# Statistics of the first normalisation: from VectorE inside the sort to accumulating activations on ScalarE

## The chip, the cores and the metric

The kernel runs on one core of one Trainium2 chip. The metric is the time of one execution on the device in microseconds. The profiles show the same core: TensorE (PE, with its weight loads PEld), VectorE (DVE), ScalarE (ACT), GpSimd (POOL) and the queue of SyncE (SP), which issues most transfers.

## What is computed

A graph layer with attention over edges, followed by a mixture of dense layers, for 6250 nodes of 256 features and 200,000 edges, all in fp32. Cut to what matters here:

```
h = (x - mean(x)) / sqrt(var(x) + 1e-5)               # first normalisation, per node over 256 features
q, k, v = split((h @ W_qkv).reshape(6250, 8, 96), 3)   # 8 heads of 32
scores = sum(q[src] * k[dst]) / sqrt(32)               # one per edge and head
att = segment softmax of scores over src, weighted sum of v[dst]
pre = layer_norm(att @ W_o + h)
out = layer_norm(gelu(pre @ W_i) @ W_out2 + pre)
x = x + out
x = x + shared_mlp(norm(x)) + top-2-of-4 experts(norm(x))
```

## The kernel before, in words

The kernel has three parts, one behind the other: `build_order`, `build_attention`, `build_dense`. The change is in `build_order` alone.

`build_order` does two things at once. The first is a bitonic sort of the edges by source node: 128 partitions x 2048 keys, 18 steps. It runs on VectorE. `compare` (L198) writes the minimum and the maximum of two halves into the other of two buffers; the steps k = 1 to 11 stay within a partition and need no other engine. After step 11 two scalings by `order_signs` hand over the two halves of the keys (`x_done`). From step 12 on, TensorE transposes the keys (`x_to_y`, L356, and `y_to_x`, L364), ScalarE copies each transposed block out of PSUM (`land`, L394), and VectorE compares again.

The second is the first normalisation and the projection to q, k and v. The node rows are loaded by seven transfers into `h`, 49 blocks of 128 nodes (`S.BLK` = 49). The mean and the variance of each node come from VectorE: behind step k = 5 it waits for the rows and runs 49 `bn_stats` (L252) and 49 `bn_aggr` (L255). GpSimd makes of them `rstd` = (var + 1e-5)^-0.5 and `shift` = -mean x rstd (L176 to L182). ScalarE applies them block by block (`norm`, L397), TensorE transposes the block and multiplies it by the weights, ScalarE copies q, k and v out of PSUM, and SP stores them. 21 blocks are projected in one run; the others follow in fours, one group after the transposes of each step from 12 to 18.

Each engine works through its own list in order. On TensorE the projections of the first 21 blocks stand ahead of the transposes of step 12:

```
for t in range(projected_after(FREE)):
    project(t)
for k in range(FREE + 1, TOP + 1):
    for a in range(2):
        x_to_y(k, a)
```

On ScalarE the list begins with the fills of `attT` and `denT` with zeros (L423, L424), then the waits for `scaled` and `measured`, the first `norm`s, the 21 projections, and the copies of step 12.

SP issues the loads first and then waits, block by block, for `q_taken` and `kv_taken` to store. GpSimd builds constants at the start, computes `rstd` and `shift`, and has nothing further to do in this part. The ordering ends with small tables; when they are stored, the attention begins.

Of the kernel before, what the change touches and what calls it, by code (L numbers as in the profile page):

```python
# [5 lines left out]
F32, BF16, I32 = mybir.dt.float32, mybir.dt.bfloat16, mybir.dt.int32  # L6
ALU, ACT, AX = mybir.AluOpType, mybir.ActivationFunctionType, mybir.AxisListType
# [35 lines left out]
def build_order(nc, S, K, x, src, dst, w_qkv):  # L43
# [10 lines left out]
    P, D, L, T, SL, TOP = S.P, S.D, S.L, S.RT, S.SL, S.BITS  # L54
# [8 lines left out]
    CH = 8  # L63
# [3 lines left out]
    with ExitStack() as ctx:  # L67
        def sb(name, shape, dt):
            return ctx.enter_context(nc.sbuf_tensor(f"order_{name}", shape, dt))
# [4 lines left out]
        def sem(name):  # L74
            return K.stack.enter_context(nc.semaphore(f"order_{name}"))
# [23 lines left out]

        w_sb = sb("w_qkv", [P, 2, 3 * D], F32)  # L100
        h = K.big[:].rearrange("p (t n) -> p t n", n=D)
        stats = sb("stats", [P, S.BLK, 6], F32)
        mv = sb("mv", [P, S.BLK, 2], F32)
        rstd = sb("rstd", [P, S.BLK], F32)
        shift = sb("shift", [P, S.BLK], F32)
        minus_half = sb("minus_half", [P, S.BLK], F32)
# [12 lines left out]
        src_in, dst_in, w_in, x_in = sem("src_in"), sem("dst_in"), sem("w_in"), sem("x_in")  # L119
# [4 lines left out]
        nodes_turned, nodes_ok, firsts = sem("nodes_turned"), sem("nodes_ok"), sem("firsts")  # L124
        slots_out, nodes_out = sem("slots_out"), sem("nodes_out")
        flags, flags_out = sem("flags"), sem("flags_out")
        measured, scaled = sem("measured"), sem("scaled")
        normed, hT_turned, hT_ok = sem("normed"), sem("hT_turned"), sem("hT_ok")
        q_ready, kv_ready, q_taken, kv_taken = sem("q_ready"), sem("kv_ready"), sem("q_taken"), sem("kv_taken")
        h_stored, zeros_out = sem("h_stored"), sem("zeros_out")  # L130
# [12 lines left out]
        def rows_of(t):  # L143
            return P if t < S.BLK - 1 else S.TAIL
# [5 lines left out]
        @block.gpsimd  # L150
        def _(pool):
            nc.gpsimd.memset(src_i[:, S.EC - 1:S.EC], S.LOW).then_inc(filled, 1)
            nc.gpsimd.memset(dst_i[:, S.EC - 1:S.EC], S.LOW).then_inc(filled, 1)
            nc.gpsimd.memset(zeros[:], 0.0).then_inc(zeroed, 1)
            nc.gpsimd.iota(part[:], pattern=[[0, 1]], base=P, channel_multiplier=1).then_inc(const, 1)
            nc.gpsimd.iota(node_key[:], pattern=[[P, S.BLK]], base=0, channel_multiplier=1).then_inc(const, 1)
            nc.gpsimd.memset(no_node[:], 0.0).then_inc(const, 1)
            pool.wait_ge(const, 3)
            nc.gpsimd.affine_select(out=no_node[:], in_=no_node[:], compare_op=ALU.is_gt, fill=S.LAST_KEY, base=S.V,
                                    pattern=[[-P, S.BLK]], channel_multiplier=-1).then_inc(const, 1)  # L160
            nc.gpsimd.memset(none[:], -1.0).then_inc(const, 1)
            nc.gpsimd.memset(h[:, S.BLK - 1, :], 0.0).then_inc(filled, 1)
            nc.gpsimd.memset(minus_half[:], -0.5).then_inc(ident_ok, 1)
            nc.gpsimd.iota(K.iota_i[:], pattern=[[1, P]], base=0, channel_multiplier=0).then_inc(ident_ok, 1)
            nc.gpsimd.memset(K.ident[:], 0.0).then_inc(ident_ok, 1)
            nc.gpsimd.memset(K.spreader[:], 0.0).then_inc(ident_ok, 1)
            pool.wait_ge(ident_ok, 4)
            nc.gpsimd.affine_select(out=K.ident[:], in_=K.ident[:], compare_op=ALU.not_equal, fill=1.0, base=0,
                                    pattern=[[-1, P]], channel_multiplier=1).then_inc(ident_ok, 1)
            nc.gpsimd.tensor_copy(K.iota_f[:], K.iota_i[:]).then_inc(ident_ok, 1)  # L170
            spread = K.spreader[:].rearrange("h (a b) -> h a b", b=S.HD)
            nc.gpsimd.affine_select(out=spread, in_=spread, compare_op=ALU.not_equal, fill=1.0, base=0,
                                    pattern=[[-1, S.H], [0, S.HD]], channel_multiplier=1).then_inc(ident_ok, 1)
            pool.wait_ge(ident_ok, 7)
            pool.wait_ge(measured, S.BLK)
            nc.gpsimd.tensor_single_scalar(rstd[:], mv[:, :, 1], 1e-5, ALU.add).then_inc(scaled, 1)  # L176
            pool.wait_ge(scaled, 1)
            nc.gpsimd.tensor_tensor(rstd[:], rstd[:], minus_half[:], ALU.pow).then_inc(scaled, 1)
            pool.wait_ge(scaled, 2)
            nc.gpsimd.tensor_tensor(shift[:], rstd[:], mv[:, :, 0], ALU.mult).then_inc(scaled, 1)  # L180
            pool.wait_ge(scaled, 3)
            nc.gpsimd.tensor_single_scalar(shift[:], shift[:], -1.0, ALU.mult).then_inc(scaled, 1)  # L182
            pool.wait_ge(scaled, 4)

        @block.vector
        def _(dve):
            n = [0]

            def then(ins):
                n[0] += 1  # L190
                ins.then_inc(step, 1)
                dve.wait_ge(step, n[0])
# [46 lines left out]
            for k in range(1, FREE + 1):  # L239
                for j in reversed(range(k)):  # L240
                    compare(xs[now], xs[1 - now], x_bit(j), 0, L)
                    now = 1 - now
                if k < FREE - 1:
                    scale_where_differ(xs[now], x_bit(k), x_bit(k + 1))
                elif k == FREE - 1:
                    low, high = sides(xs[now], x_bit(k), 0, L)
                    scale(low, even)
                    then(scale(high, odd))
                if k == 5:
                    dve.wait_ge(x_in, 16 * ((S.BLK - 1) // CH + 1))  # L250
                    for t in range(S.BLK):
                        last = nc.vector.bn_stats(stats[:, t, :], h[:, t, :])  # L252
                    then(last)
                    for t in range(S.BLK):
                        nc.vector.bn_aggr(mv[:, t, :], stats[:, t, :]).then_inc(measured, 1)  # L255
            assert now == 0
            for a in range(2):
                half = xs[0][:, a * HALF:(a + 1) * HALF]
# [128 lines left out]
        @block.scalar  # L387
        def _(act):
            at = [0]

            def land(out, a, b):
                at[0] += 1
                act.wait_ge(turned, at[0])
                nc.scalar.activation(out, turn_ps[a][b][:], ACT.Copy).then_inc(landed, 1)  # L394

            def norm(t):
                nc.scalar.activation(h[:, t, :], h[:, t, :], ACT.Identity, bias=shift[:, t:t + 1],  # L397
                                     scale=rstd[:, t:t + 1]).then_inc(normed, 1)

            def take_h(t):  # L400
                n = rows_of(t)
                act.wait_ge(hT_turned, t + 1)
                if t >= 2:
                    act.wait_ge(kv_ready, t - 1)
                nc.scalar.activation(hT[:, t % 2, :, 0:n], hT_ps[:, :, 0:n], ACT.Copy).then_inc(hT_ok, 1)

            def project(t):
                n, b = rows_of(t), t % SB
                if t + 1 < S.BLK:
                    take_h(t + 1)  # L410
                if t + 2 < S.BLK:
                    norm(t + 2)
                act.wait_ge(q_ready, t + 1)
                if t >= SB:
                    act.wait_ge(stored[b], 32 * (t // SB))
                nc.scalar.activation(qkv[0:n, b, 0:D], q_ps[0:n, :], ACT.Copy,
                                     scale=float(S.HD) ** -0.5).then_inc(q_taken, 1)
                act.wait_ge(kv_ready, t + 1)
                nc.scalar.activation(qkv[0:n, b, D:3 * D], kv_ps[0:n, :], ACT.Copy).then_inc(kv_taken, 1)

            act.wait_ge(zeroed, 1)
            nothing = zeros[:, 0:1].unsqueeze(2)
            nc.scalar.activation(K.attT[:], nothing.to_broadcast([P, 2, S.V + P]), ACT.Copy).then_inc(later, 1)  # L423
            nc.scalar.activation(K.denT[:], zeros[0:S.H, 0:1].to_broadcast([S.H, S.V + P]), ACT.Copy).then_inc(later, 1)  # L424
            act.wait_ge(scaled, 4)
            act.wait_ge(measured, S.BLK)
            norm(0)
            norm(1)
            take_h(0)
# [3 lines that stand above are left out]
                y = ys[0][:].rearrange("p (h b l c) -> p h b l c", h=2, b=2, l=4)  # L433
                x_ = xs[0][:].rearrange("p (h b c l) -> p h b l c", h=2, b=2, l=4)
                for v in (y, x_):
                    for a in range(2):
                        for b in range(2):
                            land(v[:, a, b], a, b)
                for t in range(projected_after(k - 1), projected_after(k)):
                    project(t)  # L440
            act.wait_ge(later, 2)
# [1100 lines left out]
```

## Time and profile before

| | |
|---|---|
| median of 3 runs | 3950.26 us (3942.21 to 3953.42) |
| the profiled execution | 3943.9 us |
| its span, first to last instruction | 3942.1 us |
| ordering / attention / dense part, about | 0 to 513 / 513 to 2900 / 2900 to 3942 us |
| mean granted clock of TensorE | 0.88 of full speed |

The times of the profile are in us from the start of the span. In a row of a timeline the first number is the start, the second the time until the end of the last instruction of the row; rows of one kind are merged and their number stands behind the x. What stands in brackets is the idle time of the engine just before and what ended it. In a row of waits: who waited for what, then the sum in us, the number of times and the longest. In a row of windows each engine has its busy time and its number of instructions.

### The profile page before, as it was taken

To read this page: it belongs to the slowest core of one execution; us is meant where nothing else is said; L and a number is where in the kernel's file an instruction comes from. 1 tells how busy PE (TensorE), PEld (TensorE's weight loads), DVE (VectorE), ACT (ScalarE), POOL (GpSimd) and SP (SyncE) were. 2 spreads that over 40 slices of the span, in tenths; PEclk is the share of its full clock that TensorE was granted. 3 is DMA by queue.
4 is the path that set the end of the run, shared out by engine and by line. 5 is a ranking of instruction groups with operands and counts; after the bars stand their busy time and mean duration, and the time that the engine had idled before them with its cause. 6 is when DMAs were issued, how large, how long until landed. Compare 5 with 4: busy or idle time off the path is not lost. (4 is left out here: it accounts for less than half of the span.)

```text
span 3942.1 us, 71458 instructions
## 1 busy us (share of the span) xinstructions
PE 2884.9 (73%) x15113; PEld 2243.4 (57%) x15113; DVE 3198.6 (81%) x6531; ACT 2036.2 (52%) x8383; POOL 1887.4 (48%) x1919
## 2 busy tenths in 40 slices
PE   1464347777777777777777777777758888988887
PEld 1453335655555555555555556565546676767676
DVE  9999968998999999999999999999955656565554
ACT  2232236666666666666666666666632222222222
POOL 1000057777777777777777777777720000000000
PEclk9766669899999989998899998989968899989899
DMA  3211156666666666666666666666640000000000
GB/s 104 92 62 50 43 165 196 193 196 196 194 195 194 196 196 196 195 196 195 196 196 196 196 196 193 194 196 196 198 109 15 23 19 20 21 18 21 18 21 11
DMA packets 315324, 523.29 MB, mean 133 GB/s; under 512 B 97969, under 2 KB 192290, under 8 KB 314934
## 3 DMA queue, kind: packets, MB, share of 16 engines
q0 software_dynamic: 144800, 409.84, 36.1%
q1 hardware_dynamic: 170262, 111.13, 9.8%
q14 instruction: 242, 1.98, 0.2%
q8 instruction: 20, 0.33, 0.0%
HBM read 551.96 MB, written 33.57 MB: 149 GB/s over the span
## 5 line engine op out<-in xcount | busy, mean ns | idle before, releaser
L660 POOL DMA_INDIRECT big<-kv_rows,att_idx x1810 | 1818.2, 1005 | 988.6 <-issue 517.6
L789 PE MATMUL att_sums_ps<-att_onehot,att_ev 128*128 128x128 f32 x7240 | 1104.0, 305 | 0.5
L789 PEld LDWEIGHTS att_sums_ps<-att_onehot,att_ev 128*128 128x128 f32 x7240 | 966.7, 211 | 41.9 <-issue 11.7
L868 ACT ACTIVATE att_ev<-big,att_e_act 128x32 f32<-128x32 f32 x2896 | 653.3, 308 | 34.9 <-PE att_sums_ps L792 20.2
L734 DVE TENSOR_TENSOR att_prod<-big,att_q_ps 128x1280 f32<-128x1280 f32 x362 | 534.3, 1476 | 57.3 <-DMA big<-kv_rows,att_idx 42.0
L740 DVE TENSOR_REDUCE att_raw<-att_prod 128x40 f32<-128x1280 f32 x362 | 537.7, 1485 | 0.0
L1141 POOL TENSOR_TENSOR mlp_rstd<-mlp_var,mlp_minus_half 125x2 f32<-125x2 f32 x75 | 51.9, 692 | 947.7 <-DVE mlp_var L1179 947.7
L704 DVE TENSOR_TENSOR att_ev<-big,att_e_ps 128x512 f32<-128x512 f32 x724 | 488.1, 674 | 12.4 <-issue 11.1
L837 PE MATMUL att_max_ps<-ident,att_rowmax 128*16 128x128 f32 x362 | 107.0, 296 | 388.2 <-DVE att_rowmax L753 388.1
L837 PEld LDWEIGHTS att_max_ps<-ident,att_rowmax 128*16 128x16 f32 x362 | 33.8, 93 | 518.4 <-issue 494.9
L810 PE MATMUL att_q_ps<-att_q,att_hotT 128*128 128x256 f32 x724 | 287.4, 483 | 1.0 <-ACT att_hotT L877 1.0
L1350 PE MATMUL mlp_mm_ps<-mlp_preT,mlp_w_i 128*128 128x250 f32 x800 | 236.7, 463 | 55.6 <-ACT mlp_inter L1452 27.3
L819 PE MATMUL att_hot_ps<-att_fade,att_half_spread 16*128 16x2 f32 x724 | 138.2, 258 | 176.7 <-ACT att_hotT L877 142.8
L1212 DVE TENSOR_TENSOR mlp_z<-mlp_yb_ps,mlp_pre 125x512 f32<-125x512 f32 x25 | 17.3, 692 | 291.4 <-PE mlp_yb_ps L1359 291.4
L1350 PEld LDWEIGHTS mlp_mm_ps<-mlp_preT,mlp_w_i 128*128 128x128 f32 x800 | 188.4, 241 | 102.2 <-ACT mlp_inter L1452 35.8
L897 ACT ACTIVATE attT<-attT,att_new_att,att_fadeT x724 | 234.7, 371 | 0.0
L819 PEld LDWEIGHTS att_hot_ps<-att_fade,att_half_spread 16*128 16x128 f32 x724 | 119.3, 204 | 197.8 <-issue 137.9
L926 ACT ACTIVATE att_fade<-att_half_mask,att_drop 16x2 f32<-16x2 f32 x362 | 106.6, 294 | 184.2 <-DVE att_drop L769 183.1
L763 DVE TENSOR_TENSOR_SCAN att_upto<-att_flags,att_upto,att_max_ps 16x128 f32<-16x128 f32 x362 | 169.4, 468 | 35.8 <-PE att_max_ps L837 34.7
L1359 PE MATMUL mlp_yb_ps<-mlp_w,mlp_inter 128*125 128x256 f32 x800 | 179.2, 382 | 17.3 <-ACT mlp_inter L1452 17.3
L201 DVE TENSOR_TENSOR order_x<-order_x 128x512 f32<-128x512 f32 (+1 forms) x197 | 175.2, 889 | 9.0 <-DVE order_x L205 1.3
L810 PEld LDWEIGHTS att_q_ps<-att_q,att_hotT 128*128 128x128 f32 x724 | 122.0, 212 | 93.8 <-issue 91.6
(197 smaller groups left out, 4765.6 us busy)
## 6 DMA issues: line engine op xcount, KB each, us to landing
att_q<-q_rows SPq DMA_DIRECT2D x362, 128.0 KB, 3.4
big<-kv_rows,att_idx POOLq DMA_INDIRECT x1810
kv_rows<-order_qkv SPq DMA_DIRECT2D x48, 256.0 KB, 2.0
mlp_h<-h_rows SPq DMA_DIRECT2D x25, 250.0 KB
mlp_xr<-in_x_dram SPq DMA_DIRECT2D x25, 250.0 KB
out_dram<-mlp_res SPq DMA_DIRECT2D x25, 250.0 KB
big<-in_x_dram SPq DMA_DIRECT2D x6, 1024.0 KB
q_rows<-order_qkv SPq DMA_DIRECT2D x48, 128.0 KB, 1.7
```

The lines of the kernel that those rows point to most:

```text
L201: nc.vector.tensor_tensor(b0, a0, a1, ALU.min)
L660: pool.indirect_dma_start(out=kv[b][:, j, :], out_offset=None, in_=K.kv_dram, in_offset=bass.IndirectOffsetOnAxis(ap=idx[:, u, j:j + 1], a ...
L704: nc.vector.tensor_tensor(ev[u % 2][:, slots].rearrange("p s (h c) -> p s h c", h=H), kv[b][:, slots, D:2 * D].rearrange("p s (h c) -> p s ...
L734: nc.vector.tensor_tensor(prod[:], kv[b][:, :, 0:D], q_ps[u % 2][:].unsqueeze(1).to_broadcast([P, SL, D]), ALU.mult).then_inc(multiplied, 1)
L740: nc.vector.tensor_reduce(raw[:].rearrange("p s h -> p (s h)"), prod[:].rearrange("p s (h c) -> p (s h) c", h=H), AX.X, ALU.add)\
L789: nc.tensor.matmul(att_ps[u % 2][:, k, :], ev[u % 2][:, j, k * P:(k + 1) * P], onehot[:, u, :], start=j == 0, stop=j == SL - 1)
L810: nc.tensor.matmul(q_ps[u % 2][:], hotT[:], q[u][:], start=True, stop=True).then_inc(expanded, 1)
L819: nc.tensor.matmul(fade_ps, half_spread[:], fade[:, b, :], start=True, stop=True).then_inc(spread, 1)
L868: last = nc.scalar.activation(ev[u % 2][:, j, h * S.HD:(h + 1) * S.HD], kv[b][:, j, D + h * S.HD:D + (h + 1) * S.HD], ACT.Copy, scale=e_ac ...
L897: nc.scalar.activation(K.attT[:, k, bass.ds(n0, 1)], K.attT[:, k, bass.ds(n0, 1)], ACT.Identity, bias=new_att[:, k:k + 1], scale=fadeT[:, ...
L1350: last = nc.tensor.matmul(mm_ps[m % 2][:, i, 0:N], w_i[:, k, c * P:(c + 1) * P], preT[:, k, :], start=k == 0, stop=k == 1)
L1359: last = nc.tensor.matmul(yb_ps[:, j, :], inter[:, c, j * TN:(j + 1) * TN], w_2[:, c, :], start=c == 0, stop=c == FC - 1)
```

## The change

The statistics are made by ScalarE. A first pass over the 49 blocks is a copy into a scrap buffer whose accumulator output is the sum of each node's features; one small activation turns the sums into `centre` = -mean; a second pass is a square of (x + centre), whose accumulator output is the sum of the squared distances. The fills of `attT` and `denT` stay on ScalarE and now stand behind these passes. GpSimd has three operations in place of four. VectorE's part goes. Two scrap buffers take turns, and the waits on `summed` keep an instruction from writing one that is still in use.

```
-        stats = sb("stats", [P, S.BLK, 6], F32)
-        mv = sb("mv", [P, S.BLK, 2], F32)
+        mean = sb("mean", [P, S.BLK], F32)
+        centre = sb("centre", [P, S.BLK], F32)
+        square_sum = sb("square_sum", [P, S.BLK], F32)
+        scrap = sb("scrap", [P, 2, D], F32)
...
-            pool.wait_ge(measured, S.BLK)
-            nc.gpsimd.tensor_single_scalar(rstd[:], mv[:, :, 1], 1e-5, ALU.add).then_inc(scaled, 1)
+            pool.wait_ge(measured, 2)
+            nc.gpsimd.tensor_scalar(rstd[:], square_sum[:], 1.0 / D, 1e-5, ALU.mult, ALU.add).then_inc(scaled, 1)
             pool.wait_ge(scaled, 1)
             nc.gpsimd.tensor_tensor(rstd[:], rstd[:], minus_half[:], ALU.pow).then_inc(scaled, 1)
             pool.wait_ge(scaled, 2)
-            nc.gpsimd.tensor_tensor(shift[:], rstd[:], mv[:, :, 0], ALU.mult).then_inc(scaled, 1)
-            pool.wait_ge(scaled, 3)
-            nc.gpsimd.tensor_single_scalar(shift[:], shift[:], -1.0, ALU.mult).then_inc(scaled, 1)
-            pool.wait_ge(scaled, 4)
+            nc.gpsimd.tensor_tensor(shift[:], rstd[:], centre[:], ALU.mult).then_inc(scaled, 1)
...
-                if k == 5:
-                    dve.wait_ge(x_in, 16 * ((S.BLK - 1) // CH + 1))
-                    for t in range(S.BLK):
-                        last = nc.vector.bn_stats(stats[:, t, :], h[:, t, :])
-                    then(last)
-                    for t in range(S.BLK):
-                        nc.vector.bn_aggr(mv[:, t, :], stats[:, t, :]).then_inc(measured, 1)
...
+            act.wait_ge(x_in, 16 * ((S.BLK - 1) // CH + 1))
+            for t in range(S.BLK):
+                if t >= 2:
+                    act.wait_ge(summed, t - 1)
+                nc.scalar.activation(scrap[:, t % 2, :], h[:, t, :], ACT.Copy, accum_out=mean[:, t:t + 1])\
+                    .then_inc(summed, 1)
+            act.wait_ge(summed, S.BLK)
+            nc.scalar.activation(centre[:], mean[:], ACT.Copy, scale=-1.0 / D).then_inc(measured, 1)
+            act.wait_ge(measured, 1)
+            for t in range(S.BLK):
+                act.wait_ge(summed, S.BLK + t - 1)
+                nc.scalar.activation(scrap[:, t % 2, :], h[:, t, :], ACT.Square, bias=centre[:, t:t + 1],
+                                     accum_out=square_sum[:, t:t + 1]).then_inc(summed, 1)
+            act.wait_ge(summed, 2 * S.BLK)
+            act.sem_inc(measured, 1)
             act.wait_ge(zeroed, 1)
             nothing = zeros[:, 0:1].unsqueeze(2)
...
-            act.wait_ge(scaled, 4)
-            act.wait_ge(measured, S.BLK)
+            act.wait_ge(scaled, 3)
             norm(0)
             norm(1)
             take_h(0)
```

## Rows read from the trace of the kernel before

**Rows 1.** The page, busy time of each engine.

```profile
PE 2884.9 (73%) x15113; PEld 2243.4 (57%) x15113; DVE 3198.6 (81%) x6531; ACT 2036.2 (52%) x8383; POOL 1887.4 (48%) x1919
```

**Rows 2.** Windows of 50 us in the sort, ahead of step 12.

```profile
50.00:100.00 50.00, 16.05 (x73) 13.61 (x74) 49.45 (x128) 9.25 (x22) 11.73 (x4) 1.00 0.09 33
...
150.00:200.00 50.00, 1.98 (x9) 1.98 (x10) 47.91 (x43) 0.60 (x1) 0.00 (x0) 0.50 0.00 0
```

**Rows 3.** Timeline of VectorE around the statistics.

```profile
50.18 0.76 DVE L205 TENSOR_SCALAR order_x<-order_x 128x512 f32<-128x512 f32 x2
50.97 16.11 DVE L252 BATCH_NORM_STATS2 order_stats<-big 128x6 f32<-128x256 f32 x49
67.11 3.33 DVE L255 BATCH_NORM_AGGREGATE order_mv<-order_stats 128x2 f32<-128x6 f32 x49
70.36 1.19 DVE L201 TENSOR_TENSOR order_x<-order_x 128x1024 f32<-128x1024 f32 x1
```

**Rows 4.** Timeline of GpSimd, all that it runs between 17 and 180.

```profile
70.63 1.15 POOL L176 TENSOR_SCALAR order_rstd<-order_mv 128x49 f32<-128x49 f32 x1 [66.61 <-DVE order_mv L255]
71.86 8.93 POOL L178 TENSOR_TENSOR order_rstd<-order_rstd,order_minus_half 128x49 f32<-128x49 f32 x1
80.87 0.43 POOL L180 TENSOR_TENSOR order_shift<-order_rstd,order_mv 128x49 f32<-128x49 f32 x1
81.39 1.22 POOL L182 TENSOR_SCALAR order_shift<-order_shift 128x49 f32<-128x49 f32 x1
```

**Rows 5.** Timeline of ScalarE: fills, first norms, a copy and a norm.

```profile
2.08 10.83 ACT L423 ACTIVATE attT<-order_zeros 128x12756 f32<-128x12756 f32 x1
...
12.82 5.50 ACT L424 ACTIVATE denT<-order_zeros 8x6378 f32<-8x6378 f32 x1
...
82.64 1.09 ACT L397 ACTIVATE big<-big,order_shift,order_rstd 128x256 f32<-128x256 f32 x2 [64.33 <-POOL order_shift L182]
...
89.39 0.38 ACT L405 ACTIVATE order_hT<-order_hT_ps 128x256 f32<-128x256 f32 x1
89.65 0.60 ACT L397 ACTIVATE big<-big,order_shift,order_rstd 128x256 f32<-128x256 f32 x1
```

**Rows 6.** Timeline of TensorE: last projection of the run, first transposes.

```profile
143.19 1.89 PE L347 MATMUL order_kv_ps<-order_w_qkv,order_hT 128*128 128x256 f32 x8
198.02 3.69 PE L356 MATMUL order_turn_ps<-ident,order_x 128*128 128x128 f32 x16 [52.95 <-DVE order_x L205]
```

**Rows 7.** The three longest waits of VectorE, 198 to 513.

```profile
DVE order_flag L311 <- DMA order_tile_rows<-node_table: 9.9, 1, 9.9
DVE order_y L201 <- ACT order_y L394: 2.0, 1, 2.0
DVE local L318 <- PE order_first_ps L384: 1.3, 1, 1.3
```

**Rows 8.** Timeline of VectorE, the attention's first operation.

```profile
513.23 0.06 DVE L685 MEMSET att_pad_bias<- 128x1 f32 x1 [1.33 <-PEq L67]
```

**Rows 9.** Windows of 1 us (last number GB/s), the weights' issue, us to landing.

```profile
27.00:28.00 1.00, 0.00 (x0) 0.00 (x0) 0.93 (x4) 0.00 (x0) 0.00 (x0) 1.00 0.80 259
28.00:29.00 1.00, 0.00 (x0) 0.00 (x0) 1.00 (x2) 0.00 (x0) 0.00 (x0) 1.00 0.19 71
...
19.80 2.06 SPq L457 DMA_DIRECT2D order_w_qkv<-in_L_gnn_W_qkv_dram  x1
...
order_w_qkv<-in_L_gnn_W_qkv_dram SPq DMA_DIRECT2D x1, 768.0 KB, 10.6
```

**Rows 10.** Groups of ScalarE by shape: the norm, and a small one.

```profile
L862 ACT ACTIVATE att_e_act<-att_shifted 128x8 f32<-128x8 f32 x362 | 69.6, 192 | 0.0
...
L397 ACT ACTIVATE big<-big,order_shift,order_rstd 128x256 f32<-128x256 f32 x49 | 29.2, 598 | 64.3 <-POOL order_shift L182 64.3
```

**Rows 11.** Groups of VectorE by shape, 90 to 140 and then 150 to 190.

```profile
L201 DVE TENSOR_TENSOR order_x<-order_x 128x1024 f32<-128x1024 f32 x21 | 25.7, 1225 | 0.7
...
L201 DVE TENSOR_TENSOR order_x<-order_x 128x1024 f32<-128x1024 f32 x16 | 19.6, 1225 | 0.5
```

More of the change, by code:

```diff
@@ L126, in build_order @@
         flags, flags_out = sem("flags"), sem("flags_out")
-        measured, scaled = sem("measured"), sem("scaled")
+        summed, measured, scaled = sem("summed"), sem("measured"), sem("scaled")
         normed, hT_turned, hT_ok = sem("normed"), sem("hT_turned"), sem("hT_ok")
```

## The prediction, made before the changed kernel was run

> **What bounds the kernel now.** I read the busy table first: VectorE is busy 81% of the span, ScalarE 52% [rows 1]. Such a share is a mean over stages, so I went to the windows of the sort, where the change is. There VectorE works 49.45 of 50 us between 50 and 100 us and 47.91 of 50 between 150 and 200, while ScalarE works 9.25 and 0.60 [rows 2]. The sort is VectorE's chain alone. The timeline of VectorE shows the statistics inside that chain without a gap: the scalings of step k = 5 start at 50.18, the 49 `bn_stats` at 50.97, the 49 `bn_aggr` at 67.11, the next compare at 70.36 [rows 3]. Everything VectorE does from there to the first transposes waits for VectorE.
>
> Who consumes the statistics? GpSimd turns them into `rstd` and `shift`, four operations up to 82.61 [rows 4]. ScalarE then normalises and serves the projection of 21 blocks of nodes; its first `norm` is at 82.64 [rows 5]. TensorE ends those projections at 143.19 + 1.89 = 145.08 and then waits 52.95 us for VectorE's half of the sort, to start the first transposes at 198.02 [rows 6]. So the statistics are wanted far earlier than the path needs them, and the path is VectorE's.
>
> After 198 the two engines alternate. In the whole stretch to the end of the ordering VectorE waits for others only 9.9 us for the row table's transfer, 2.0 us for ScalarE's first copies and 1.3 us for TensorE at the very end; no other wait is longer [rows 7]. These waits are all counted from work that VectorE itself finished a moment before, so a VectorE that is early moves them all early. The attention and the dense part come behind the ordering, block by block: the first operation of the attention on VectorE is at 513.23 [rows 8]. They see none of this change.
>
> **What the change takes away.** The 49 + 49 statistics instructions on VectorE, and a wait for the input rows at k = 5 that cost nothing. The gap that closes runs from 50.97 to 70.36: 19.39 us, which is 16.11 for the first group plus 3.33 for the second less a little overlap [rows 3]. That is the gain, if nothing else becomes late.
>
> **What it adds on ScalarE.** Its order is now: wait for the node rows; 49 copies that accumulate a sum; one small scaling; 49 squares that accumulate; the two fills of `attT` and `denT`; the first `norm`. The fills ran from 2.08 to 18.32 before, 16.24 us, waiting for nothing [rows 5]. Now they stand behind the statistics.
>
> Start. The DMA rate falls from 259 to 71 GB/s between the windows at 27 and 28 us, and the weights, issued behind the rows at 19.80, land 10.6 us after, at 30.4 [rows 9]. The rows are there between 25 and 30.4; I take 28.
>
> Price of an accumulating activation. The trace has none. From below: a 128x256 copy is followed after 0.26 us by the next instruction (89.39 to 89.65), and two `norm`s with two operands take 1.09 us together, 0.49 apart [rows 5]. From above: no overlap at all, 598 ns for a `norm` and 192 ns, the smallest SBUF to SBUF activation, for a read-out of the accumulator as an instruction of its own [rows 10], plus 0.09 us from one operation to its dependent one (GpSimd ends at 81.30 and starts at 81.39 [rows 4]): 0.88 us. I take a plain copy at 0.30 and a square with one operand at 0.40, inside the 0.26 to 0.49, and add 0.2 for the read-out: 0.5 and 0.6 us. The waits on `summed` look two instructions back, so with two scrap buffers they should be met when they are reached. Sum: 49 x 0.5 + 49 x 0.6 = 53.9 us, with 0.6 for the small scaling and its two waits 54.5. Bounds: 98 x 0.26 = 25.5 and 98 x 0.88 = 86.2.
>
> Then: statistics end at 28 + 54.5 = 82.5. GpSimd has one operation less; the other three, 1.15 + 8.93 + 0.43 with small gaps [rows 4], end near 93.3, hidden under the fills, which end at 82.5 + 16.2 = 98.7. First `norm` at 98.7 against 82.64: the projections move 16.1 us later, to 145.08 + 16.1 = 161.2 on TensorE. Behind ScalarE's waits stand only its own fills and projections. SP's stores of q and kv wait for `q_taken` and `kv_taken` and start 16 us later; nothing else stands in its queue there. GpSimd has nothing behind `scaled` until the attention.
>
> Deadline. VectorE hands over its half at 198.02 - 19.39 = 178.6. TensorE is free at 161.2, so there are 17.4 us to spare. In other terms the first `norm` may be as late as 82.64 + (178.6 - 145.1) = 116.1, the statistics may end at 116.1 - 16.2 = 99.9 and each of the 98 may cost (99.9 - 28.6) / 98 = 0.73 us. Costed at nothing, then, are the statistics, hidden under VectorE's compares from 28 to 178; without that cover each costs its time in full.
>
> **A rule that speaks against it.** VectorE needs 19.4 us for the statistics and ScalarE by my sum 54.5, nearly three times as much [rows 3, 5]. The Trainium skill ("ScalarE: Activation LUTs", Rules for kernel authors) says to use VectorE and not ScalarE for adds and multiplies, as it is up to about 3 times faster per element in bf16. Three times 19.4 would by that page be an estimate of 58 us in place of 54.5; the sum would come out the same, as the limit is 71.3. By that rule the work is in the wrong place, and by these rows it still has the room.
>
> **Other side effects.** ScalarE's reads beside the sort could slow VectorE. They don't: a compare's 1225 ns mean is the same between 90 and 140 us, where ScalarE is at work, and between 150 and 190, where it is idle [rows 11]. Nothing for that. TensorE's clock is granted at half (the 1.2 GHz level) from 150 to 200, after it went idle, so the first transposes run low [rows 2, 6]. With a pause of 17 us in place of 53 I expect the same. Were it high there, VectorE's 2.0 us wait [rows 7] would shrink by about 1 us, half of it.
>
> **The sum.** The profiled execution took 3943.9 us. 3943.9 - 19.4 = 3924.5. It lies 6.4 us below the median of the runs, 3950.3, whose spread is 3942 to 3953. For the median I forecast 3950.3 - 19.4 = 3930.9 us, 0.49% faster.
>
> **Rivals.**
> A. As above: ScalarE's work fits, the gap closes in full. 3930.9, alone from 3923 to 3939. Chance 0.80.
> B. ScalarE is late. At the upper price of 0.88 and a start at 30.4 the statistics end at 117.2, the first `norm` is at 133.4, 17.3 us past 116.1, and the gain is 2.1 us: 3948. For it: the accumulating form is unseen, and the two-buffer waits could serialise it. Against it: TensorE alone had 53 us to spare. Chance 0.12; in a third of it the price is under 0.80 (0.73 + 7.4 / 98) and over 12 us remain.
> C. Slower: each accumulating activation takes a full pass through the engine, a read-out and a wait's round trip, none overlapping. It ties at 0.73 + 19.4 / 98 = 0.93 us each and is 0.3% slower from 1.05. At 1.2 us the 98 take 117.6 us, the first `norm` is at 162.4, 46.3 late: 3950.3 + 46.3 - 19.4 = 3977. Against it: the dearest kind of 128x256 activation has a mean of 598 ns [rows 10], so every instruction would have to cost two of them. Chance 0.03.
> D. The 19.4 us are taken but given back in the attention, whose pace VectorE, ScalarE and the gathers share, or lie inside a spread of 11 us among runs of one kernel: 3941 to 3951. Chance 0.05.
>
> **How the numbers follow.** About 0.3% (12 us) is what a measurement of this kernel can tell from no change. Faster by more: A and the third of B, 0.84. Within: the rest of B and D, 0.13. Slower: C, 0.03. The range takes A with the spread of the runs on both sides and the near part of B: 3921 to 3941.
>
> **What would show it.** VectorE's timeline goes from the scaling at 50.18 straight to the compare, with no statistics between. The accumulating copies start at 25 to 30 and show 0.5 us apart, the squares 0.6. The fills start at 82 and the first `norm` at 99. TensorE's first transposes start at 178.6 and still wait for VectorE, some 17 us. The attention's first instruction is at 493.8 in place of 513.2. The forecast is wrong if the first transposes wait for ScalarE or for TensorE's own projections, if compares beside the statistics are longer than 1225 ns, or if the span behind the ordering changes by over 5 us.

## The result and the profile after

The changed kernel takes 3912.57 us (median of 4 runs, 3911.78 to 3913.48) against 3949.15 for the kernel before (median of 4, 3942.21 to 3953.42): a ratio of 0.9909, 95% interval 0.9892 to 0.9926. That is 36.6 us less. I had forecast 19.4 less, and 3912.57 lies below the lowest value of my range, 3921. The direction was right, the size was not: some 12 us of the gain came from the attention, where I had looked for none.

The profiled execution of after took 3911.8 us, that of before 3943.9: 32.1 us apart, of the 36.6 between the medians. First the ordering, where the change is. VectorE's timeline after, beside [rows 3], has nothing between the scaling and the compare:

```profile
50.19 0.76 DVE L204 TENSOR_SCALAR order_x<-order_x 128x512 f32<-128x512 f32 x2
50.98 1.23 DVE L200 TENSOR_TENSOR order_x<-order_x 128x1024 f32<-128x1024 f32 x1
```

ScalarE's timeline after, beside [rows 5]. Each accumulating activation is a pair of rows, the activation and a read-out of the accumulator:

```profile
28.66 0.42 ACT L417 ACTIVATE order_scrap<-big 128x256 f32<-128x256 f32 x1 [26.59 <-DMA big<-in_x_dram]
28.98 0.19 ACT L417 ACTIVATION_READ_ACCUMULATOR order_scrap<-big 128x1 f32 x1
29.08 0.40 ACT L417 ACTIVATE order_scrap<-big 128x256 f32<-128x256 f32 x1
...
72.26 0.50 ACT L424 ACTIVATE order_scrap<-big,order_centre 128x256 f32<-128x256 f32 x1
...
72.98 10.83 ACT L430 ACTIVATE attT<-order_zeros 128x12756 f32<-128x12756 f32 x1
...
89.12 1.08 ACT L389 ACTIVATE big<-big,order_shift,order_rstd 128x256 f32<-128x256 f32 x2
```

The rows land at 28.66. The first of the 49 copies starts at 28.66 and the last at 47.8, one every 0.40 us; the squares start every 0.49; the statistics are done at 72.8 and the first `norm` comes at 89.12. GpSimd's three operations, beside [rows 4], are hidden under the fills:

```profile
73.48 9.14 POOL L180 TENSOR_TENSOR order_rstd<-order_rstd,order_minus_half 128x49 f32<-128x49 f32 x1
82.70 0.41 POOL L182 TENSOR_TENSOR order_shift<-order_rstd,order_centre 128x49 f32<-128x49 f32 x1
```

TensorE's first transposes, beside [rows 6], still wait for VectorE, now 26.11 us, and start 19.38 us earlier than before:

```profile
178.64 3.69 PE L348 MATMUL order_turn_ps<-ident,order_x 128*128 128x128 f32 x16 [26.11 <-DVE order_x L204]
```

And the attention's first operation on VectorE, beside [rows 8], comes 20.1 us earlier (the 0.7 beyond 19.38 fits its waits for its own scalings on the way, 2.0 us before and 1.1 after):

```profile
493.11 0.06 DVE L691 MEMSET att_pad_bias<- 128x1 f32 x1 [1.33 <-PEq L67]
```

The other 12 us are in the attention, whose code the change doesn't touch. The row of its product names the first and the last start (here the kernel before, then after):

```profile
L734 DVE TENSOR_TENSOR att_prod<-big,att_q_ps x362: 1467/1469/1489, 526.6 to 2893.4; 128x1280 f32<-128x1280 f32 x181
```

```profile
L740 DVE TENSOR_TENSOR att_prod<-big,att_q_ps x362: 1467/1487/1490, 506.5 to 2861.0; 128x1280 f32<-128x1280 f32 x181
```

2366.8 us before, 2354.5 after: 12.3 less. From the last product to the end of the span it is 1048.7 and 1049.0 us, the same. So 20.1 + 12.3 - 0.3 = 32.1 us, the whole difference of the spans.

What changed in the attention? Here are the waits of ScalarE and VectorE that differ most, and the transfers on the queue of instructions (packets, MB, share), 530 to 2800 us, kernel before:

```profile
ACT att_hotT L877 <- issue: 122.0, 42, 3.4
DVE att_esum L712 <- ACT att_e_ps L861: 98.8, 49, 3.1
DVE att_prod L734 <- DMA big<-kv_rows,att_idx: 40.0, 93, 1.6
q14 instruction: 217, 1.78, 0.3%
```

The same of after:

```profile
ACT att_hotT L883 <- issue: 8.5, 42, 0.2
DVE att_esum L718 <- ACT att_e_ps L867: 7.5, 22, 0.6
DVE att_prod L740 <- DMA big<-kv_rows,att_idx: 100.2, 224, 2.0
q14 instruction: 6, 0.05, 0.0%
```

Before, ScalarE stands still 42 times for 2.9 us on average, waiting for nothing that the profile shows ("issue"). The attention is a loop of 8 tiles per pass. The timeline shows a pause once per pass, at the first activation, right behind the branch back, and none at the tiles between:

```profile
1001.19 0.28 ACT L877 ACTIVATE att_hotT<-att_hot_ps 128x128 f32<-128x128 f32 x1 [2.70 <-issue]
1007.41 0.25 ACT L877 ACTIVATE att_hotT<-att_hot_ps 128x128 f32<-128x128 f32 x1
...
1054.93 0.28 ACT L877 ACTIVATE att_hotT<-att_hot_ps 128x128 f32<-128x128 f32 x1 [3.42 <-issue]
```

Beside them stand 217 transfers on the queue of instructions, 1.78 MB or 8.2 KB each, some five per pass. After, there are 6. The two belong together in time. In the second pause above, 1051.5 to 1055 us, the queue moves one packet:

```profile
q14 instruction: 1, 0.01, 0.6%
```

The same holds for all 43 pauses over 2 us in the trace of before: exactly one such packet lies in each, and ScalarE goes on 1.0 to 1.4 us after its end. So ScalarE's pause is a wait for instructions. This is how a missing cause looks in a profile: no row of the changed lines, only an engine's "issue" time and a queue that nobody reads.

The gain there is smaller than the pauses. ScalarE's fell by 113.5 us and VectorE's wait for the exponentials by 91.3, but its wait for the gathers grew from 40.0 to 100.2: the attention runs into its other limit. Over the attention as a whole VectorE stands idle 26.5 us less (219.2 to 192.7) and is counted busy 14.2 longer (2147.6 to 2161.8) with the same operations, which leaves the 12.3; why the busy time grew I did not test.

### The profile page after: what moved, and what is told of

Its sections match the earlier page's. It is cut to its first block and busy times, and to the rows that moved or that the text cites. A ratio compares the mean times of both kernels' runs of the same rounds, so it can differ in the third digit from the quotient of the medians.

```text
span 3910.0 us, 71555 instructions
## 1 busy us (share of the span) xinstructions
PE 2915.4 (75%) x15113; PEld 2278.4 (58%) x15113; DVE 3193.6 (82%) x6433; ACT 2084.5 (53%) x8580; POOL 1876.9 (48%) x1918
## 5 line engine op out<-in xcount | busy, mean ns | idle before, releaser
L795 PE MATMUL att_sums_ps<-att_onehot,att_ev 128*128 128x128 f32 x7240 | 1141.3, 312 | 3.6 <-ACT denT L905 1.4
L795 PEld LDWEIGHTS att_sums_ps<-att_onehot,att_ev 128*128 128x128 f32 x7240 | 1000.3, 217 | 44.5 <-issue 17.8
L912 ACT ACTIVATE att_fadeT<-att_hot_ps 128x2 f32<-128x2 f32 x362 | 62.4, 172 | 241.6 <-PE att_hot_ps L825 241.6
L1365 PEld LDWEIGHTS mlp_yb_ps<-mlp_w,mlp_inter 128*125 128x125 f32 x800 | 147.9, 187 | 48.3 <-ACT mlp_inter L1458 22.4
```

The source lines that it names most:

```text
L795: nc.tensor.matmul(att_ps[u % 2][:, k, :], ev[u % 2][:, j, k * P:(k + 1) * P], onehot[:, u, :], start=j == 0, stop=j == SL - 1)
L1365: last = nc.tensor.matmul(yb_ps[:, j, :], inter[:, c, j * TN:(j + 1) * TN], w_2[:, c, :], start=c == 0, stop=c == FC - 1)
```

## Experiments

**Undoing one half each.** First, both kinds of statistics in one kernel: VectorE's for use, ScalarE's for nobody. The waits on `summed` are left out of the cut.

```
             # in the kernel before, ahead of the fills on ScalarE
+            for t in range(S.BLK):
+                ... activation(scrap[:, t % 2, :], h[:, t, :], ACT.Copy, accum_out=mean[:, t:t + 1])
+            ... activation(centre[:], mean[:], ACT.Copy, scale=-1.0 / D)
+            for t in range(S.BLK):
+                ... activation(scrap[:, t % 2, :], h[:, t, :], ACT.Square, bias=centre[:, t:t + 1],
+                               accum_out=square_sum[:, t:t + 1])
...
```

> The kernel before with the two accumulating passes added on ScalarE into tiles that nobody reads; VectorE keeps its statistics. Theory (the place of ScalarE's code): the attention's loop stands where it stands in the changed kernel, so the 43 pauses of ScalarE of 2.9 us each are gone, the attention starts at 513 as before and is 12 to 17 us shorter: about 3932 to 3937 us against 3949. Rival (the attention is shorter because VectorE's own code or its start time changed): VectorE is as before, so the pauses and the attention stay: 3949.

Measured: 3935.96 us, ratio 0.9969 (0.9958 to 0.998), 11.5 us below the 3947.45 that the kernel before had beside it. The attention starts at 512.8, as before; the pauses are gone (8.5 us) and so are the transfers (8). The rival falls: VectorE's code was untouched.

Second, VectorE without statistics and ScalarE's list as before. GpSimd and ScalarE wait for `measured` once in place of 49 times (not in the cut); the output is then not the layer's, which changes no instruction behind it.

```
                 if k == 5:
                     dve.wait_ge(x_in, 16 * ((S.BLK - 1) // CH + 1))
-                    for t in range(S.BLK):
-                        last = nc.vector.bn_stats(stats[:, t, :], h[:, t, :])
-                    then(last)
-                    for t in range(S.BLK):
-                        nc.vector.bn_aggr(mv[:, t, :], stats[:, t, :]).then_inc(measured, 1)
+                    nc.vector.memset(mv[:], 1.0).then_inc(measured, 1)
...
```

> The kernel before without any statistics: VectorE fills the tile of means and variances with ones in one operation, so the normalisation is left out in effect; ScalarE's list is as before. Theory (the place of ScalarE's code): the ordering ends 19.4 us earlier, at about 493.7, the pauses of ScalarE in the attention stay, and so does its length: 3929 to 3930. Rival (VectorE's code or the earlier start shortens the attention): as the changed kernel, 3912.

Measured: 3925.41 us, ratio 0.9949 (0.9931 to 0.9966), 22.0 less than the kernel before beside it; the forecast was 19.4. In the profile the attention starts at 492.8, 20.4 earlier, and the pauses (119.4 us) and the transfers (216) are all there. The attention lasts 2367.2 us, as before. The remaining 1.6 us I can't place; runs of the kernel before spread from 3940 to 3953.

**The place alone.** The next two add copies that do nothing useful:

```
+        pad = sb("pad", [P, N], F32)
...
             nc.scalar.activation(K.denT[:], zeros[0:S.H, 0:1].to_broadcast([S.H, S.V + P]), ACT.Copy).then_inc(later, 1)
+            for i in range(N):      # N = 197 in the kernel before, 59 in the changed one
+                nc.scalar.activation(pad[:, i:i + 1], zeros[:, 0:1], ACT.Copy)
```

> The kernel before with 197 one-element-per-partition copies on ScalarE behind the fills, where it is idle, as many instructions as the change adds to it. Theory (the place of the code alone, not what the instructions do): the instruction transfers in the attention fall from 222 to under 20, the attention is 12 to 17 us shorter, total 3932 to 3937. Rival (what matters is the reading of the node rows or the later fills): the attention stays as before, 3949.

Measured: 3936.00 us, ratio 0.9971 (0.996 to 0.9982). 197 idle copies give what the real passes gave: pauses 8.5 us, 9 transfers, 11.5 us less.

> The changed kernel with 59 more one-element copies on ScalarE behind the fills, which brings the shift of the loop from 197 to 256 instructions. An instruction transfer of before moved 8.2 KB, 128 instructions of 64 bytes by the estimate of the theory, so a shift of 256 should put the loop where it was in such blocks. Theory: the pauses and the 222 transfers come back, the ordering still ends near 493, the attention is as long as before: 3929 to 3930. Rival (the place doesn't matter, or the period is another): 3912, as the changed kernel.

Measured: 3925.06 us, ratio to the kernel before 0.9943 (0.9926 to 0.9959), which is 12.5 us above the changed kernel's 3912.57. 59 copies ahead of a loop that doesn't contain them bring back its pauses (the changed kernel itself was not run again beside this one; the medians of the kernel before in the batches of several runs are 3949.15, 3947.45 and 3946.04, so a difference of times across batches carries some 3 us, the lengths within a profile do not):

```profile
ACT att_hotT L886 <- issue: 119.1, 42, 3.5
DVE att_esum L721 <- ACT att_e_ps L870: 98.2, 51, 3.0
q14 instruction: 216, 1.77, 0.3%
```

The ordering still ends at 493.1. So the two halves are separate: about 20 us from VectorE's list, 12 from the place of ScalarE's loop. The copies also need a tile `pad`, which moves the addresses of other tiles; that this is not the cause is seen in three kernels with a shift of 197 to 199, whose added tiles differ (one has the `pad`, one the statistics' tiles, one these in place of VectorE's) and whose state is the same.

**Which places pause?** Six more shifts of the kernel before, by the same copies, one run each.

> The kernel before with 32 one-element copies on ScalarE behind the fills. Open is how far ScalarE's loop must move until the pauses go. The listing gives the loop 283 instructions. Theory of small blocks (the 8.2 KB of one transfer, 128 instructions): after 32 the state may change or not. Theory of the Trainium skill (Runtime: NRT & Kernel Launch, Instruction fetch mechanics): a window of two pages of 256 instructions, and a loop that spans a third page pauses at the branch back; by that estimate pauses come in a stretch of starts of at least 283 - 256 = 27 out of every 256, so 32 more may or may not leave it. Either way the number of instruction transfers is about 240 with pauses, or about 29 without, and nothing between.

> As the run with 32, with 64 copies. If 32 has left the stretch with pauses, 64 has too, under both theories.

> As the run with 32, with 128 copies. This one tells the theories apart: with small blocks of 128 the loop stands as before and the pauses and the 217 transfers of the attention stay; with pages of 256 it doesn't, and they are gone (under 20 transfers, attention about 12 us shorter), as 256 brought them back and 197 took them away.

> The kernel before with 16 one-element copies on ScalarE. With pauses at shifts of 0, 128 and 256 and none at 32, 64 and 197 (69 past 128), the state depends on the shift within 128. Where the stretch with pauses ends above 0 is open: at 16 either about 240 instruction transfers and 3946, or about 29 and 3932.

> As with 16, with 96 copies: where the stretch with pauses begins below 128. A loop of a bit over 283 instructions reaches over two borders of blocks of 128 always and over a third one in 27 or more of 128 starts, so I expect one stretch of at least 27 starts with pauses around 0: at 96 more likely without than with.

> As with 96, with 112 copies: more likely with pauses, about 240 transfers and 3946. Of 16 and 112 at least one must have them if the stretch is 27 or longer.

All in one table, with the shift of ScalarE's code against the kernel before, in instructions of every kind ahead of the loop as its traces have them. The 98 activations with their 98 read-outs and the small scaling are 197; with what signals and waits add the change is 198, so the 59 copies land at 257 and not at 256. The times of 16 to 128 copies are single runs. The attention's length is from the first to the last start of its product; pauses and transfers are those from 530 to 2800 us.

| kernel | shift | pauses, us | transfers | attention, us | time, us |
|---|---|---|---|---|---|
| before | 0 | 122.0 | 217 | 2366.8 | 3949.15 |
| no statistics | 0 | 119.4 | 216 | 2367.2 | 3925.41 |
| 16 copies | 16 | 119.9 + 32.6 | 214 | 2386.4 | 3964.16 |
| 32 copies | 32 | 7.8 | 9 | 2356.1 | 3931.75 |
| 64 copies | 64 | 7.8 | 9 | 2354.8 | 3932.34 |
| 96 copies | 96 | 7.8 | 8 | 2356.6 | 3934.43 |
| 112 copies | 112 | 122.8 | 217 | 2369.5 | 3947.86 |
| 128 copies | 128 | 119.2 | 217 | 2366.0 | 3947.45 |
| both kinds of statistics | 199 | 8.5 | 8 | 2358.7 | 3935.96 |
| 197 copies | 197 | 8.5 | 9 | 2357.3 | 3936.00 |
| after | 198 | 8.5 | 6 | 2354.5 | 3912.57 |
| after, four more fills (below) | 202 | 8.5 | 8 | 2355.3 | 3929.09 |
| after, 59 copies | 257 | 119.1 | 216 | 2367.4 | 3925.06 |

In all runs the state goes by the shift within 128 instructions: pauses at 0, 128 and 257, none at 32, 64 and 96 nor at 197 to 202, which is 69 to 74 past 128. 64 is not a period, as 64 has none. The stretch with pauses runs from somewhere over 96 to somewhere below 32 past the next multiple, so it has 33 to 63 places. 128 fits the 8.2 KB of one transfer if an instruction has 64 bytes (an estimate: 8.2 KB over 128).

The length of the loop fits too, but not by the number that I used. The trace has 310 instructions of ScalarE from one branch back to the next, every kind counted, and not the 283 of my expectations. With 283 a third border of blocks of 128 would be crossed from 283 - 256 = 27 places in 128, fewer than the 33 seen; with 310 from 54, which lies between 33 and 63. The Trainium skill ("Runtime: NRT & Kernel Launch", Instruction fetch mechanics) says that instructions come in blocks of 256, that two blocks are held, and that a taken branch out of them waits for a transfer. The pause behind the branch back agrees with the last part; the size doesn't: with blocks of 256 a loop of 310 would have one stretch of pauses in 256 places, and here there are two, around 0 and around 128, with 32, 64 and 96 clear between them. So here the measurement decides for 128 on ScalarE.

At 16 I expected one of two states and got a third. A second pause appears in nearly every pass, a few activations behind the first, and the attention is 20 us longer than in the kernel before. These pauses, too, end 1.0 to 1.3 us behind the end of a transfer of instructions, all 42 of them. The waits of ScalarE there:

```profile
ACT att_hotT L880 <- issue: 119.9, 41, 3.5
ACT denT L897 <- issue: 32.6, 40, 1.4
```

**The deadline.** The last one tests the part of the prediction that held untested in all others: that ScalarE may be late up to a point and costs one for one behind it.

```
+            for i in range(4):      # the changed kernel
+                nc.scalar.activation(K.attT[:], nothing.to_broadcast([P, 2, S.V + P]), ACT.Copy).then_inc(later, 1)
+                act.wait_ge(later, i + 1)
             nc.scalar.activation(K.attT[:], nothing.to_broadcast([P, 2, S.V + P]), ACT.Copy).then_inc(later, 1)
...
```

> The changed kernel with the fill of attT done five times in place of once on ScalarE, one behind the other: 4 x 10.8 = 43.3 us more ahead of the first norm. Theory of the deadline (the prediction's: the first norm may come at 116.1): the first norm moves from 89.1 to 132.4, TensorE's projections end about 16 us after VectorE's half is ready, and the ordering ends 16 us later, at about 509; total 3912 + 16 = 3928. Rival (ScalarE's time ahead of the norm is on the path in full): 43 us later, 3955. Rival (it is hidden anyway): 3912.

Measured: 3929.09 us, ratio to the kernel before 0.9958 (0.9944 to 0.9972), 16.5 above the changed kernel (15.0 between the profiled executions). The first `norm` is at 132.55 and the attention starts at 509.0. Of 43.4 us more work 27.5 were free. ScalarE's norm, TensorE's transposes and VectorE's first compare behind them:

```profile
132.55 1.08 ACT L389 ACTIVATE big<-big,order_shift,order_rstd 128x256 f32<-128x256 f32 x2
...
195.14 2.07 PE L348 MATMUL order_turn_ps<-ident,order_x 128*128 128x128 f32 x16
...
196.95 0.69 DVE L200 TENSOR_TENSOR order_y<-order_y 128x512 f32<-128x512 f32 x1 [17.57 <-ACT order_y L386]
```

The transposes stand right behind the projections, with no pause for VectorE, and VectorE waits 17.57 us in place of 2.04. The transposes took 2.07 us in place of 3.69: the granted clock was full (1.00) in that stretch, TensorE having been at work until then, against half (0.50) in the changed kernel, where it had paused for 26 us. They start 16.50 us later than in the changed kernel and VectorE's compare 15.66.

## Why the prediction was wrong, point by point

- **The gap on VectorE** (19.39 us): right. The transposes came 19.38 earlier and the attention 20.1.
- **The rows' arrival** (28): right, 28.66.
- **The price of an accumulating activation** (0.5 and 0.6 us): too high; 0.40 and 0.49. I had added the read-out's 0.2 in full to the copy's pitch. Its row is 0.19 long but half of that lies beside its neighbours. The statistics ended at 72.8, not 82.5, and the first `norm` came at 89.12, not 98.7. It cost nothing either way: both are ahead of the deadline.
- **The deadline** (116.1 for the first `norm`): right. At 132.55 the first transposes should start 16.4 us later; they started 16.50 later. The ordering ended 15.9 later, as the transposes ran at the full clock, and the time was 16.5 higher.
- **VectorE's compares beside ScalarE's reads**: right, unchanged at 1225 ns:

```profile
L200 DVE TENSOR_TENSOR order_x<-order_x 128x1024 f32<-128x1024 f32 x17 | 20.8, 1225 | 0.6
```

- **TensorE's clock at the first transposes**: right, the 16 took 3.69 us as before, behind a pause of 26.11.
- **Rule against ScalarE** (the Trainium skill, "ScalarE: Activation LUTs", Rules for kernel authors): ScalarE needed 44.1 us (28.66 to 72.8) for what took VectorE 19.4, 2.3 times as long, so the rule's direction agrees, though the page's figure is for bf16 and this is fp32 in two passes against one. It was free because ScalarE was idle and the deadline was far.
- **"They see none of this change"**, said of the attention and the dense part: this step failed. It holds for the dense part (1049.0 against 1048.7 us) and not for the attention. I took "behind it in time, and no shared data" for "independent". They share the list of each engine. The change adds 198 instructions to ScalarE's, and all its later code moves. The term that the sum lacked, put at nothing without a row for it, is the 12.3 us of the attention; the span behind the ordering changed by 12.0 (3428.9 to 3416.9), over the 5 that I had named as a sign of being wrong. What could have warned me was in the profile of before: 242 transfers of instructions, and 124.6 us of "issue" on the attention's first activation.

```profile
q14 instruction: 242, 1.98, 0.2%
L877 ACT ACTIVATE att_hotT<-att_hot_ps 128x128 f32<-128x128 f32 x362 | 91.5, 253 | 135.6 <-issue 124.6 <-PE att_hot_ps L802 11.0
```

- **The base of the sum**: I took 19.4 from the median. The medians lie 36.6 apart and the profiled executions 32.1, as the profiled one of before lies 5.2 below its median and that of after 0.8. Why the runs of the kernel before spread over 11 us and those of the changed kernel over 1.7 stays open.

No rival of mine was the right one. D had the attention change, but only as a loss.

## What to carry to other kernels

Before you say that a later loop "sees nothing" of a change, read its "issue" waits at the first instruction behind the branch back and the transfers of instructions: where an engine's loop pauses once per pass, as ScalarE's did here, a change to that engine's code ahead of it can take the pause away, keep it or add one, and a few dozen idle instructions ahead of the loop test that by itself. For work moved to an idle engine, work out the latest time at which its consumer needs it: ahead of that it is free, behind it it costs one for one.

## What the runs showed of the hardware that I had not expected

- ScalarE's loop, 310 instructions per pass in the trace, pauses 2.8 to 2.9 us per pass at some places of its code, with some five transfers of 8.2 KB per pass, and 0.2 us at others. The state was the same at shifts of 0, 128 and 257. At a shift of 16 a second pause of 0.8 us on average joined it, and the kernel ran 14 us slower than before, in one run.
- An accumulating activation of 128x256 costs 0.40 us from start to start (copy) and 0.49 (square with a per-partition bias), the read-out being a row of 0.19 us of its own.
- What stays open: how many blocks ScalarE holds, why five are fetched per pass, what the second pause at 16 is, and the exact ends of the stretch with pauses (between 96 and 112, and between 16 and 32). Whether other engines' loops have such places was not tried.
